# A linear attention and mixture-of-experts layer: head scaling two units behind, output projection one slot later, routing counted between value tiles, expert weights asked for ahead of the last stores

**Profile.** How to read it: one execution, slowest core, us unless ns; L and a number is a source line. 1 busy time by engine, 2 the same in 40 slices (tenths; PEclk the granted TensorE clock), 3 DMA queues, 4 the chain that set the end, 5 groups by cost and what they waited for, 6 DMA issues and landing times.

```text
span 2086.4 us, 27768 instructions
## 1 busy us (share of the span) xinstructions
PE 2024.9 (97%) x11096; PEld 1664.5 (80%) x11096; DVE 918.4 (44%) x1791; ACT 557.6 (27%) x985; POOL 728.6 (35%) x600
## 2 busy tenths in 40 slices
PE   7899999999989999999999999999999999999996
PEld 5687778777768888888888888888888888888885
DVE  5777777777654224323423432432342224324311
ACT  5222322232323123212312412321232123123210
POOL 3544455445523223242531433323133214233211
PEclk9999999999999999999999999999999999999998
DMA  5121112202233214233421622422153116224021
GB/s 176 62 83 53 51 63 82 68 26 93 63 103 111 38 50 108 70 67 68 129 46 48 152 44 65 98 80 41 51 122 67 31 47 157 41 62 110 26 31 20
DMA packets 85500, 151.36 MB, mean 73 GB/s; under 512 B 18304, under 2 KB 18304, under 8 KB 85360
## 3 DMA queue, kind: packets, MB, share of 16 engines
q1 hardware_dynamic: 61168, 105.63, 15.9%
q0 software_dynamic: 24048, 43.76, 12.4%
q10 hardware_dynamic: 144, 0.01, 0.0%
HBM read 109.82 MB, written 39.53 MB: 72 GB/s over the span
## 4 chain that ended last, share of the span: by engine, by line
PE 90%; issue 3%; DVE 3%; POOL 2%; DMA 1%; ACT 1%; SPq 0%; POOLq 0%; DVEq 0%
PE bank L1171 44%; PE bank L1435 33%; PE bank L1294 4%; PE bank L1470 2%; PE bank L1178 1%; PE bank L1220 1%; POOL head_scale L539 1%; PE bank L1283 1%; PE bank L1277 1%; PE bank L1261 1%; POOL qdT L496 1%; DVE squares L954 1%; DMA raw_weights<-in_L_ffn_w 1%; DVE turned L949 0%; DVE gated L947 0%
## 5 line engine op out<-in xcount | busy, mean ns | idle before, releaser
L1120 DVE SCALAR_TENSOR_TENSOR h_lo<-bank,h_hi 128x512 fp32r<-128x512 f32 x256 | 176.8, 690 | 763.1 <-ACT h_hi L786 712.7
L583 POOL DMA_INDIRECT gathered<-xn_rows,gather_row x304 | 323.9, 1066 | 484.4 <-DVE x_blocks L1002 290.8
L1435 PE MATMUL bank<-w_hi,h_hi 128*128 128x512 f32 x1024 | 399.6, 390 | 8.2 <-DVE h_lo L1120 8.2
L1171 PE MATMUL bank<-xT_hi,w_hi 128*128 128x512 f32 x1024 | 398.9, 390 | 0.9 <-issue 0.9
L1435 PE MATMUL bank<-w_lo,h_hi 128*128 128x512 f32 x1024 | 399.3, 390 | 0.0
L1435 PE MATMUL bank<-w_hi,h_lo 128*128 128x512 f32 x1024 | 399.3, 390 | 0.0
L1171 PE MATMUL bank<-xT_lo,w_hi 128*128 128x512 f32 x1024 | 398.6, 389 | 0.0
L1171 PE MATMUL bank<-xT_hi,w_lo 128*128 128x512 f32 x1024 | 398.4, 389 | 0.0
L786 ACT ACTIVATE h_hi<-bank 128x512 fp32r<-128x512 f32 x256 | 152.9, 597 | 814.7 <-PE bank L1171 756.7
L596 POOL DMA_INDIRECT out_rows<-y,add_row x80 | 128.9, 1611 | 550.7 <-ACT y L779 477.5
L1435 PEld LDWEIGHTS bank<-w_hi,h_hi 128*128 128x128 f32 x1024 | 192.8, 188 | 49.4 <-DVE h_lo L1120 9.1
(11 more groups left out here) (196 smaller groups left out, 2376.8 us busy)
## 6 DMA issues: line engine op xcount, KB each, us to landing
raw_weights<-in_L_ffn_w SPq DMA_DIRECT2D x256, 256.0 KB
x_in<-in_L_attn_x SPq DMA_DIRECT2D x32, 256.0 KB, 3.5
xn_rows<-xn SPq DMA_DIRECT2D x32, 256.0 KB, 2.4
x_res<-in_L_attn_x SPq DMA_DIRECT2D x32, 256.0 KB, 4.3
out_rows<-y_attn SPq DMA_DIRECT2D x32, 256.0 KB
gathered<-xn_rows,gather_row POOLq DMA_INDIRECT x304
out_rows<-y,add_row POOLq DMA_INDIRECT x80, 5.9
attn_raw<-in_L_attn_Wq SPq DMA_DIRECT2D x4, 256.0 KB, 5.8
```

The lines of the kernel that those rows point to most:

```text
L583: pool.indirect_dma_start(xg[:, nth % 2, q * P:(q + 1) * P], None, xn_pieces, bass.IndirectOffsetOnAxis(ap=gather_row[:, col, q:q + 1], ax ...
L1120: v_.scalar_tensor_tensor(h_lo[f % 2][:, 0:n * P], h_bank[f % 2][:, 0:n * P], 0.0, h_hi[f % 2][:, 0:n * P].bitcast(F32), ALU.max, ALU.subt ...
L1171: last = mm(dest, at(left[l], t), at_r(right[r], t), start=(i == 0), stop=(i == n - 1))
L1435: last = mm(y_bank[i][:, :], hx[f % 2][:, part], wx[c][:, f % FPC, :], start=(f == 0 and l == 0), stop=(f == FT - 1 and l == 2))
```

**Timings so far.**

| | before |
|---|---|
| time, median of 3 runs | 2087.44 us (2087.12 to 2087.57) |
| profiled execution | 2088.16 us, span 2086.4 us |
| TensorE matmul busy | 2024.9 us (97%) |
| TensorE weight load busy | 1664.5 us (80%) |
| VectorE busy | 918.4 us (44%) |
| ScalarE busy | 557.6 us (27%) |
| GpSimd busy | 728.6 us (35%) |
| mean granted clock of TensorE | 0.991 |
| chain that ended last | PE 90%, issue 3%, DVE 3%, POOL 2% |

**Computes.**

```python
x = L0_attn_x
xn = _layernorm(x, axis=-1)
x = x + attention(xn, ...) + experts(xn, ...)

# attention: causal linear attention in chunks of 128, state S with decay
q, k, v = (silu(xn @ W).reshape(b, n, H, hd) for W in (Wq, Wk, Wv))
def step(S, inp):
    scores = einsum('bchd,bshd->bhcs', qb, kb) * D[None]
    o_intra = einsum('bhcs,bshd->bchd', scores, vb)
    o_inter = einsum('bchd,bhde->bche', qb, S) * q_decay[None, :, :, None]
    S_new = chunk_decay * S + einsum('bshd,bshe->bhde', kb * k_decay, vb)
    return (S_new, o_intra + o_inter)
o = o * sigmoid((xn @ Wg1) @ Wg2)
og = o.reshape(b, n, H, hd)
og = og * rsqrt(mean(og * og, axis=-1, keepdims=True) + EPS)
attention = (og.reshape(b, n, d) * norm_w) @ Wo

# experts: top 2 of softmax, a capacity of C slots for each expert
probs = softmax(xr @ Wg); gate_vals, expert_idx = top_k(probs, 2)
pos = place of each (token, choice) in its expert, in order; kept = pos < C
h = relu(einsum('ecd,edf->ecf', dispatched, w1))
expert_out = einsum('ecf,efd->ecd', h, w2)
out = sum over the two choices of gate * kept * expert_out
```

**Modification.** It delays the scaling of heads by one unit: the mean square of unit u-1 is followed by the scaling of unit u-2, ahead of the states, and turning it back follows the states. Two alternating buffers hold what this keeps longer. The output of a group is projected in the second unit of the next group, no longer in the first. The router's choice, counts and slots of a group are made while its value tiles are projected, and five of a group's eight routing DMAs are issued there, ahead of its first unit; for the first group four are issued ahead of the loop and four behind the decayed k and q of unit 1. The output weights are split, and the second group's statistics taken, ahead of the loop. At the start the decays are loaded by SyncE's queue, and the decay tables stand between the splits of x and of the q weights. At the end the raw blocks 8 to 15 of expert 0 are asked for ahead of the last four stores, and the last rows are added in place, in the order 0, 1, 3, 2, the last of them behind the first low part of h.

```diff
         small_lo = asb("small_lo", [P, DT, HD + EXPERTS], F32R)
-        logitsT = asb("logitsT", [P, GT])
+        logitsT = asb("logitsT", [HD + EXPERTS, GT])
...
         gated = asb("gated", [P, GT])
-        turned = asb("turned", [P, GT])
-        squares = asb("squares", [P, GT])
-        squares_last = asb("squares_last", [P, GT])
+        turned_even = asb("turned_even", [P, GT])
+        squares = asb("squares", [P, 2, GT])
...
         diff = asb("diff", [P, P])
+        asb("under_first_rows", [P, 736])
+        turned_odd = asb("turned_odd", [P, GT])
...
         last_out_bank, first_bank = [proj[0], proj[1], sc[0], t_bank], [sc[1], sc[2], sc[3], sc[1]]
+        LAST_Y = [0, 1, 3, 2]
...
-        def expert_blocks(eng, e, main, spare, skipped):
...
+        def spares_of(eng, e):
             wait(eng, ("spare_known", 1))
-            used = [eng.value_load(spare_used[0:1, i, e:e + 1], min_val=0, max_val=1) for i in range(SPARES)]
+            return [eng.value_load(spare_used[0:1, i, e:e + 1], min_val=0, max_val=1) for i in range(SPARES)]
...
+        def expert_blocks(eng, e, main, spare, skipped, used=None):
...
+            used = used or spares_of(eng, e)
...
         def turned_of(u):
-            return logitsT[:, :] if u == ATTN_UNITS - 2 else turned[:, :]
+            return (turned_odd if u % 2 else turned_even)[:, :]
...
         def squares_of(u):
-            return squares_last[:, :] if u == ATTN_UNITS - 2 else squares[:, :]
+            return squares[:, u % 2, :]
...
+            def store_last_y(nth, j):
...
+                sp.wait_ge(S["y_ready"], TILES - TPG + nth + 1)
+                t = TILES - TPG + j
+                sp.dma_start(out[t * P:(t + 1) * P, :], x_res[:, j, :]).then_inc(y_stored[t % 2], 16)
...
+            sp.dma_start(ld_row[:, :], log_decay.partition_broadcast(P)).then_inc(S["decays_loaded"], 16)
...
                 g, i = u // GROUPS, u % GROUPS
-                if i == 0:
-                    if g == 0:
-                        store_xn(TPG)
-                        store_xn(TPG + 1)
-                        load_x(2 * TPG)
-                        load_x(2 * TPG + 1)
-                    if g == SUPERS - 1:
...
-                        sp.wait_ge(S["xn_turned"], TILES)
-                        for s in xn_stored:
-                            sp.wait_ge(s, 16 * SUPERS)
-                        for n in range(UNITS):
-                            load_unit(0, n)
-                    if g > 0:
-                        for j in range(TPG):
-                            store_y(TPG * (g - 1) + j)
-                    if g == SUPERS - 1:
-                        sp.wait_ge(S["routed"], 16 * TOP * TILES)
-                        sp.dma_start(slot_rec[:, main_cols, :], main_slots[0]).then_inc(S["rec_loaded"], 16)
-                        sp.dma_start(slot_rec[:, spare_cols, :], spare_slots[0]).then_inc(S["rec_loaded"], 16)
+                if u == 0:
+                    for t in range(TPG, 2 * TPG):
+                        store_xn(t)
+                    for t in range(2 * TPG, 3 * TPG):
+                        load_x(t)
+                if u == ATTN_UNITS - GROUPS:
...
+                    sp.wait_ge(S["xn_turned"], TILES)
+                    for s in xn_stored:
+                        sp.wait_ge(s, 16 * SUPERS)
+                    for n in range(UNITS):
+                        load_unit(0, n)
+                    sp.wait_ge(S["routed"], 16 * TOP * TILES)
+                    sp.dma_start(slot_rec[:, main_cols, :], main_slots[0]).then_inc(S["rec_loaded"], 16)
+                    sp.dma_start(slot_rec[:, spare_cols, :], spare_slots[0]).then_inc(S["rec_loaded"], 16)
+                if i == 1 and g > 0:
+                    for j in range(TPG):
+                        store_y(TPG * (g - 1) + j)
...
-            for j in range(TPG):
-                store_y(TILES - TPG + j)
+            for n in range(UNITS, 2 * UNITS):
+                load_unit(0, n)
+            for nth, j in enumerate(LAST_Y):
+                store_last_y(nth, j)
...
             for e in range(EXPERTS):
-                for u in range(UNITS, UNITS_PER_EXPERT):
+                for u in range(UNITS if e else 2 * UNITS, UNITS_PER_EXPERT):
...
             mask_tables(0, HPG)
-            mask_tables(HPG, HEADS)
...
             decayed_q(0)
+            mask_tables(HPG, HEADS)
...
+            ROUTES = [(t, r) for t in range(TPG) for r in range(TOP)]
...
+            for t, r in ROUTES[:4]:
+                route(0, t, r)
+            norm_scale(2)
+            norm_scale(3)
...
                     head_scales(u - 1)
-                if i == 0 and g > 0:
-                    for t in range(2):
-                        for r in range(TOP):
-                            route(g, t, r)
...
                     decayed_q(u + 1)
-                if g == i == 0:
-                    norm_scale(2)
-                    norm_scale(3)
                 if i == 0:
-                    for t in range(2 if g > 0 else 0, TPG):
-                        for r in range(TOP):
-                            route(g, t, r)
-                    if 0 < g < SUPERS - 1:
-                        norm_scale(2 * (g + 1) + 1)
-                if i == GROUPS - 1 and g < SUPERS - 2:
-                    norm_scale(2 * (g + 2))
+                    for t, r in ROUTES[5 if g else 4:]:
+                        route(g, t, r)
+                if i == 1 and 0 < g < SUPERS - 1:
+                    norm_scale(2 * (g + 1) + 1)
+                if i == GROUPS - 1 and g < SUPERS - 1:
+                    if g < SUPERS - 2:
+                        norm_scale(2 * (g + 2))
+                    for t, r in ROUTES[:5]:
+                        route(g + 1, t, r)
...
             a = nc.scalar
-            act.dma_start(ld_row[:, :], log_decay.partition_broadcast(P)).then_inc(S["decays_loaded"], 16)
...
-            def weights_high(n):
+            def weights_high(n, ts=range(DT)):
...
                     act.wait_ge(S["norm_col_halved"], 1)
-                for t in range(DT):
+                for t in ts:
...
-            decay_tables(range(HPG, 2 * HPG))
+            decay_tables(range(HPG, 10))
             xnT_high(0)
+            decay_tables(range(10, 12))
             xnT_high(1)
-            decay_tables(range(2 * HPG, HEADS))
+            weights_high("q", (0,))
             xnT_high(2)
+            weights_high("q", (1,))
             xnT_high(3)
-            weights_high("q")
+            weights_high("q", (2, 3))
+            decay_tables(range(12, HEADS))
...
             gate_high(0)
-            for t in range(TPG):
+            silu_v(0)
+            weights_high("o")
+            for t in range(1, TPG):
...
                     silu_k(u + 1)
-                if u == 0:
-                    weights_high("o")
+                if 1 < u < ATTN_UNITS - 1:
+                    oT_high(u - 2)
...
                         xnT_high(TPG * (g + 1) + j)
-                if 0 < u < ATTN_UNITS - 2:
-                    oT_high(u - 1)
...
+            def turn_back(u):
...
             norm_pair(0)
-            normalise(0)
-            normalise(1)
             norm_pair(1)
-            normalise(2)
-            normalise(3)
+            for t in range(TPG):
+                normalise(t)
...
             choose(0)
+            weights_low("o")
+            read_counts(0)
+            give_slots(0)
+            norm_pair(2)
+            norm_pair(3)
...
                 mask(u, range(HPG))
-                if u == ATTN_UNITS - 3:
-                    first_rows()
+                if u == 0:
+                    for t in range(TPG, 2 * TPG):
+                        normalise(t)
...
                     mean_square(u - 1)
-                if i == 0:
-                    read_counts(g)
+                if u > 1:
+                    scale_heads(u - 2)
                 states(u)
-                if i == 0:
-                    give_slots(g)
-                    if g == SUPERS - 1:
...
-                        v_.tensor_scalar(spare_used[:, 0, :], taken[0:1, :], float(MAIN), None, ALU.is_gt)
-                        v_.tensor_scalar(spare_used[:, 1, :], taken[0:1, :], float(MAIN + P), None, ALU.is_gt).then_inc(S["spare_known"], 1)
+                if u > 1:
+                    turn_back(u - 2)
+                    oT_low(u - 2)
...
                         xnT_low(TPG * (g + 1) + j)
-                if 0 < u < ATTN_UNITS - 2:
-                    scale_heads(u - 1)
-                    oT_low(u - 1)
...
                     split_low(0, FPC + 1)
-                if u == ATTN_UNITS - 1:
-                    scale_heads(u - 2)
-                    oT_low(u - 2)
                 gate_output(u)
-                if u == 0:
-                    weights_low("o")
-                    norm_pair(2)
-                if i == 0:
-                    if g > 0:
-                        add_residual(TPG * (g - 1), proj[0])
```

(58 more changed lines are left out.)

**Forecast.** TensorE, busy 97% of the span, was taken to bound the kernel, so only gaps and lower-clock stretches could be won. 13 + 11 + 6 + 1 = 31 us off 2087.4 gave about 2056, with 2049 to 2067 for 8 in 10.

**Effect.** About level: a run takes 0.35% less time than it did.

The kernel takes 2078.62 us in place of 2087.44 us (median of five runs each): a ratio of 0.9965, with a 95% interval of 0.9953 to 0.9976. It became 8.8 us faster, where 31 us were forecast. The profiled execution has a span of 2076.8 us, 9.6 us less than before.

What follows compares the result with a forecast made beforehand.

Steps and rivals of the forecast that it cites:

- the start: Start of the attention: about 14 us to be had from TensorE's gaps and low clock, 13 taken, plus 1 for earlier splits.
- the hand-over to the experts: From attention to experts: with raw blocks loaded before, the second down product ends near 605 instead of 616.2, gaining 11 us.
- the gaps of the first units: TensorE's idle time and lower clock from 60 to 120 us, to shrink by routing DMAs issued elsewhere: 13 us gained.
- the earlier splits: At the start, x is split before the decay tables are through: 1 us gained.
- VectorE's work that had moved ahead of the first mask: At the start of the attention, this work may give back 1 or 2 us of about 14.
- The end of each group: VectorE's scaling waits there for the head scale; scaling two units behind removes that wait, 6 us gained in all.
- The strongest way to the other side: VectorE late in each of 32 units, 1.1 us each: 35 us given back, time 2092; slower by over 0.2% had 0.03.

**Why the prediction was wrong.**

The forecast was 2056 us, with a range of 2049 to 2067; the kernel takes 2078.6. Against the kernel before it gained 11.6 us at the start and 11.3 us at the hand-over to the experts, and lost 14.1 us between them. The main cause of the difference is that the change put five indirect DMAs of GpSimd beside the scores of the first unit in each of seven groups, where TensorE's signals to the other engines come up to 4.7 us late. With 30 of these 35 DMAs left out the kernel took 2060.4 us, 18.2 us less. With 8.3 us of other GpSimd work in their place it took 2059.5 us, so the DMAs cost the time and not the occupied engine.

- The hand-over to the experts, forecast at 11 us: right. With raw blocks 8 to 15 asked for ahead of the last stores, the second down product ends 16.4 us behind the start of the first up product, in place of 27.7 us, and takes 2.72 us in place of 5.49. That is 11.3 us. No run changed this part alone.
- The start, forecast at 14 us (13 for the gaps of the first units and 1 for the earlier splits): 11.6 us. The first scores start 2.8 us earlier, more than said; no run tells how much of it the order of the splits gave. The first three units gave 8.8 us in place of 13. The prediction set 1 or 2 us aside for VectorE's work that had moved ahead of the first mask, but what came late was GpSimd's: the two rstd of the second group (the reciprocal standard deviations of its layer norm) stood behind four DMAs that waited 5.05 us for the table's first values to land; VectorE normalised and only then made the states of unit 0, and TensorE idled 4.1 us and lost clock. With the two rstd alone put ahead of the DMAs the kernel took 2073.8 us, 4.8 us less. The loss in units 0 and 1 is not steady: four kernels with the same code there lost 2.2 to 5.9 us in their profiled executions.
- The end of each group, forecast at 6 us gained by scaling heads two units behind: this is the step that failed; the stretch lost 14.1 us. The gain named was there: without the early DMAs, and with the two rstd ahead, 1.6 us of idle time are left from 120 to 460 us, where 5.7 us were before. But the prediction's sum has no term for moving five routing DMAs of each group ahead of its first unit. It counted such DMAs only as time on GpSimd, where a head scale and kdT had stood behind them, and put their effect on TensorE's signals at nothing, without a reason. In groups 1 to 5 the mask started 3.9 us behind the end of the scores and the copy of kd 4.0 to 4.7 us behind its transposes, in groups 6 and 7 2.5 and 3.3 us, and the first unit of a group took 12.2 to 13.6 us in place of 10.0. Over seven groups that is 20.7 us in the profiled execution; taken off the stretch, it would have gained 6.6 us, an estimate close to the forecast 6.
- The prediction also missed what had covered these DMAs. The kernel before issued eight of them in the first unit of each of groups 1 to 7, beside 11.1 us of output projection, and its first unit took 21.35 us, only 0.2 us above the sum of its work. The change projects one unit later. With all the routing DMAs of groups 1 to 7 back at their old places and the rest as changed, the kernel took 2094.1 us: the first units fell to 10.0 us, and the second ones rose from 21.1 to between 26.2 and 27.0.
- The strongest way to the other side was put on VectorE, at 1.1 us in each of 32 units. This did not come: without the DMAs the first units take 10.0 us with the same order on VectorE and ScalarE, and the mask starts 0.07 us behind the scores.

With both causes taken away at once (30 early DMAs left out, the two rstd ahead) the kernel took 2055.7 us, which is the forecast's sum. That is not a version of the kernel, since 30 records are missing; it shows that the two causes are worth 22.9 us together, where 22.6 us were missing. That it meets 2056 so closely is in part luck. In its profiled execution the start gains 17.9 us where 14 were forecast, and the middle stretch 2.8 us where 6 were, of which group 7, which kept its DMAs, cost 2.0 us; the two misses nearly cancel. The hand-over gains 11.3 us again.

What stays open is the mechanism inside the chip: whether the small matmuls themselves finish late beside the DMAs or only their signals do. The profiler's rows of TensorE cannot tell, as their ends are modelled. Signals between VectorE and ScalarE were not late. In the kernel before, VectorE's low part (468.49) followed the end of ScalarE's high part (468.46) at once, in the middle of such DMAs. But VectorE, free again at 469.18, still waited 0.18 us for the attend, which had ended at 468.13:

```profile
467.84 0.62 ACT L701 CAST oT_hi<-normed 128x512 fp32r<-128x512 f32 x1 [0.75 <-DVE normed L957]
...
468.49 0.69 DVE L961 TENSOR_TENSOR oT_lo<-normed,oT_hi 128x512 fp32r<-128x512 f32 x1 [0.69 <-ACT oT_hi L701]
469.36 0.69 DVE L947 SCALAR_TENSOR_TENSOR gated<-tanh_g,bank 128x512 f32<-128x512 f32 x1 [0.18 <-PE bank L1283]
```

Other DMA traffic is not needed for it either: in group 7 nothing but the indirect DMAs ran in that time, and the mask was 2.5 us late. In groups 1 to 5 rows of x and xn were moved at the same time, some 1.05 MB, and it was 3.9 us late; whether the one makes the other was not tried, nor whether fewer DMAs at a time cost less.

**What to carry to other kernels.**

An indirect DMA issued by GpSimd has two prices: the issue, about 1.3 us each here, and what it does to the signals of TensorE that other engines wait for at that moment. Before such DMAs are moved to a place where GpSimd is free, ask what TensorE signals there and who waits for it. Beside the output projection of 11.1 us they were all but free (0.2 us a group), and so were four beside a unit's projections and state update; beside the scores, 32 small matmuls with waiting readers, five cost 2 to 3.5 us a group. And when work is moved, ask what it covered where it stood.

**What the runs showed of the hardware.**

TensorE's signals can be far behind the ends that the profile gives for its matmuls. Beside five indirect DMAs the signal of a block of 32 small score matmuls came 3.9 us late in groups 1 to 5 and 2.5 us late in groups 6 and 7, and 0.07 us late without them. The signal of a value tile (twelve 128x512 matmuls) at the first DMA came within 0.1 us, and so did that of a state update (eight matmuls) beside two of four DMAs. Such a wait has no cause among the rows: it is put down to "remote" (5.60 and 5.09 us), and it is found by holding the start of the waiting instruction against the end of the one that it waits for. In the kernel before, too, the gating of a first unit began late behind the attend's end, beside such DMAs: 1.2 us in group 6 (468.13 to 469.36) and 3.1 us in group 7 (537.16 to 540.22). It did no harm there, beside the output projection.

The granted clock can fall with a short gap: behind the idle time of 4.1 us in unit 0 the stretch from 44 to 60 us had a mean clock of 0.89, full speed being 2.4 GHz and the lower level 1.2, and the attend's 32 matmuls took 1.80 us in place of 1.01. It does not always: with the routing DMAs back in their old places TensorE idled 3.0 us in one piece in this stretch, and the clock stayed at 1.00.
